# Epsilon in the row statistics, broadcast output rows, and block normalisation on GpSimd, in a four-layer graph kernel on eight cores

## The diff under test

The statistics of a row get three more numbers, behind the six that the chip's statistics instruction writes: two zeros and 128 times epsilon, so that the aggregation yields a variance with epsilon in it. The separate addition (`vare`) goes. The output rows of a block of layer 3 are made by a multiplication with a broadcast reciprocal and an addition over 128 columns, in place of four instructions over 32 columns. `block_norm` moves from DVE to POOL, behind the power on the same engine. The costs of the plan and its table of urgencies are new (the table is cut here), and the urgencies of the attention steps can now differ by layer.

```diff
--- before.py
+++ after.py
@@ -59,27 +59,27 @@
 TENSOR, SCALAR, VECTOR, GPSIMD = "tensor", "scalar", "vector", "gpsimd"
 COSTS = {
-    "score": {TENSOR: 0.22}, "turn": {TENSOR: 0.46}, "sum": {TENSOR: 1.06}, "ctx": {TENSOR: 0.45}, "ctxT": {TENSOR: 0.45},
-    "wo": {TENSOR: 0.9}, "x1T": {TENSOR: 0.24}, "up": {TENSOR: 0.9}, "down": {TENSOR: 0.88}, "rel": {TENSOR: 0.9},
-    "relout": {TENSOR: 0.88}, "y1T": {TENSOR: 0.26}, "s2": {TENSOR: 0.75}, "targets": {TENSOR: 0.95}, "targets3": {TENSOR: 0.5}, "wh": {TENSOR: 0.9},
-    "sum2": {TENSOR: 0.9}, "y2T": {TENSOR: 0.25}, "s3": {TENSOR: 0.75}, "h3": {TENSOR: 0.9}, "sum3": {TENSOR: 1.06},
+    "score": {TENSOR: 0.22}, "turn": {TENSOR: 0.48}, "sum": {TENSOR: 1.02}, "ctx": {TENSOR: 0.62}, "ctxT": {TENSOR: 0.58},
+    "wo": {TENSOR: 1.05}, "x1T": {TENSOR: 0.27}, "up": {TENSOR: 0.87}, "down": {TENSOR: 0.88}, "rel": {TENSOR: 0.86},
+    "relout": {TENSOR: 0.88}, "y1T": {TENSOR: 0.26}, "s2": {TENSOR: 0.88}, "targets": {TENSOR: 0.95}, "targets3": {TENSOR: 0.47}, "wh": {TENSOR: 0.93},
+    "sum2": {TENSOR: 1.0}, "y2T": {TENSOR: 0.25}, "s3": {TENSOR: 0.82}, "h3": {TENSOR: 0.9}, "sum3": {TENSOR: 1.02},
     "pv3T": {TENSOR: 0.12},
-    "exp": {SCALAR: 0.67}, "evac": {SCALAR: 0.52, VECTOR: 0.62}, "sums_out": {SCALAR: 0.52}, "ctxT_out": {SCALAR: 0.52},
+    "exp": {SCALAR: 0.66}, "evac": {SCALAR: 0.5, VECTOR: 0.61}, "sums_out": {SCALAR: 0.52}, "ctxT_out": {SCALAR: 0.52},
     "x1T_out": {SCALAR: 0.52}, "up_out": {SCALAR: 0.58, VECTOR: 0.66}, "split_hi": {SCALAR: 0.52},
     "split_mid": {SCALAR: 0.52},
     "rel_out": {SCALAR: 0.52, VECTOR: 0.62}, "y1T_out": {SCALAR: 0.52}, "wh_out": {SCALAR: 0.52}, "y2T_out": {SCALAR: 0.52},
-    "targets_out": {SCALAR: 0.52}, "prelu": {SCALAR: 0.65}, "pv3": {SCALAR: 0.17},
-    "qk_hi": {SCALAR: 0.65}, "qk_mid": {SCALAR: 0.6}, "qk_rest": {VECTOR: 0.7}, "qk_lo": {VECTOR: 0.63},
-    "b3w": {VECTOR: 0.2}, "prep": {TENSOR: 1.7}, "prep_out": {VECTOR: 1.0}, "qk": {TENSOR: 0.95}, "select": {TENSOR: 0.66}, "sym": {TENSOR: 0.52}, "load_adjT": {GPSIMD: 0.9},
+    "targets_out": {SCALAR: 0.52}, "prelu": {SCALAR: 0.62}, "pv3": {SCALAR: 0.17},
+    "qk_hi": {SCALAR: 0.65}, "qk_mid": {SCALAR: 0.55}, "qk_rest": {VECTOR: 0.7}, "qk_lo": {VECTOR: 0.63},
+    "b3w": {VECTOR: 0.2}, "prep": {TENSOR: 0.8}, "prep_out": {VECTOR: 1.0}, "qk": {TENSOR: 0.95}, "select": {TENSOR: 0.66}, "sym": {TENSOR: 0.52}, "load_adjT": {GPSIMD: 0.9},
     "select_out": {SCALAR: 0.52, VECTOR: 0.62}, "v": {TENSOR: 1.0},
     "v_out": {VECTOR: 0.6},
     "mask": {VECTOR: 0.62}, "bias0": {VECTOR: 0.62}, "ctx_out": {VECTOR: 0.6},
-    "wo_out": {VECTOR: 0.72}, "stats": {VECTOR: 0.8}, "center": {VECTOR: 0.53}, "norm": {VECTOR: 0.53},
+    "wo_out": {VECTOR: 0.72}, "stats": {VECTOR: 0.76}, "center": {VECTOR: 0.62}, "norm": {VECTOR: 0.55},
     "down_out": {VECTOR: 0.75},
     "split_rest": {VECTOR: 0.6}, "split_lo": {VECTOR: 0.6}, "rel_masks": {VECTOR: 0.6}, "relout_out": {VECTOR: 0.75},
-    "masks": {VECTOR: 1.4}, "s2_out": {VECTOR: 0.2}, "s3_out": {VECTOR: 0.37}, "h3_out": {VECTOR: 0.62},
-    "pv2": {VECTOR: 1.2}, "pv3_out": {VECTOR: 1.6}, "block_norm": {VECTOR: 0.27},
-    "rstd": {GPSIMD: 0.85}, "block_rstd": {GPSIMD: 0.5}, "residual0": {GPSIMD: 2.5},
+    "masks": {VECTOR: 1.4}, "s2_out": {VECTOR: 0.2}, "s3_out": {VECTOR: 0.3}, "h3_out": {VECTOR: 0.62},
+    "pv2": {VECTOR: 1.1}, "pv3_out": {VECTOR: 1.25}, "block_norm": {GPSIMD: 0.45},
+    "rstd": {GPSIMD: 0.75}, "block_rstd": {GPSIMD: 0.6}, "residual0": {GPSIMD: 2.5},
     "residual1": {GPSIMD: 1.25}, "residual2": {GPSIMD: 1.25}}
 HOP = 0.2
 RELEASE = {("qk", 0): 4.7, ("v", 0): 6.0, ("sym", 0): 10.2, ("b3w", 0): 17.0, ("qk", 1): 15.0, ("v", 1): 15.0, ("sym", 1): 32.0,
@@ -279,6 +279,11 @@
           "exp": ("seq", DEEP, "turn", 0), "turn": ("seq", 2, "evac", 0), "evac": ("seq", 0, None, 0)}
+def name_of(stage, n):
+
+    return f"{stage} of layer {n[0]}" if isinstance(n, tuple) and len(n) == 4 else stage
+
+
 def plan():
@@ -327,6 +332,7 @@
     while ready:
         best = None
         for step in ready:
+            stage, b, n = step
             more = limits(step)
             if more is None or any(s not in done for s in more):
                 continue
@@ -337,7 +343,8 @@
                     start = max(start, done[s] + hop)
                 if engine == VECTOR and step[0] == "evac":
                     start += SPARED
-                urgency = way_from(step) + URGENCY.get(step[0], 0.0) + URGENCY.get(f"{step[0]} {step[1]}", 0.0)
+                name = name_of(stage, n)
+                urgency = way_from(step) + URGENCY.get(name, 0.0) + URGENCY.get(f"{name} {b}", 0.0)
                 urgency += HASTE if step[1] == 0 else 0.0
                 key = (round(start / SLACK), -urgency, start + length)
                 if best is None or key < best[0]:
@@ -375,46 +382,55 @@
 URGENCY = {
...
-    "block_norm 0": 100.5, "block_norm 1": 53.5, "block_rstd": 23.5, "block_rstd 0": 157.5, "block_rstd 1": 223.5,
...
+    "b3w": 164.5, "b3w 0": -89, "b3w 1": 36, "bias0": 170.5, "bias0 0": 27, "bias0 1": 98.5, "block_norm": -59.5,
...
 SPARED = 0
-HASTE = 9
-SLACK = 0.114
+HASTE = -32
+SLACK = 0.042
 PLANNED, USES = plan()
...
@@ -514,8 +530,8 @@
         rel_sums = hT
         assert R == F
         t_s, u_s = each("t_s", [P, C, P]), each("u_s", [P, C, P])
-        stats, mv = each("stats", [P, C, 6]), each("mv", [P, C, 2])
-        vare, rstd = each("vare", [P, C]), each("rstd", [P, C])
+        stats, mv = each("stats", [P, C, 9]), each("mv", [P, C, 2])
+        rstd = each("rstd", [P, C])
         x1, x1T = sb("x1", [P, C, P]), sb("x1T", [P, N])
         y0, y0_rest, y0_parts = sb("y0", [P, C, P]), sb("y0_rest", [P, C, P]), sb("y0_parts", [P, 3, C, P], bf16)
         y1, y1T = each("y1_", [P, C, P]), [t[:] for t in xT_s]
@@ -666,6 +682,10 @@
                                     pattern=[[-1, P]], channel_multiplier=1).then_inc(pool_const, 1)
             load_adj(adj_s[0], adj[0], adj_loaded[0])
             nc.gpsimd.memset(half_neg[:], -0.5).then_inc(pool_const, 1)
+
+            for b in range(BATCH):
+                nc.gpsimd.memset(stats[b][:, :, 6:8], 0.0).then_inc(pool_const, 1)
+                nc.gpsimd.memset(stats[b][:, :, 8:9], P * EPS).then_inc(pool_const, 1)
             nc.gpsimd.memset(V[0][:], 1.0).then_inc(V_ones, 1)
             nc.gpsimd.memset(V[1][:], 1.0).then_inc(V_ones, 1)
             pool.dma_start(xT_s[1][:], xT[1]).then_inc(xT_loaded[1], 16)
@@ -673,7 +693,7 @@
             pool.wait_ge(parts_stored[0], 16 * 2 * 3)
             load_stack(pool, 0, STACK_HEADS[0][0], range(SHARED, 2 * PRODUCTS), stack_shared)
             load_adj(adj_s[1], adj[1], adj_loaded[1])
-            pool.wait_ge(pool_const, 3)
+            pool.wait_ge(pool_const, 3 + 2 * BATCH)
             def load_adjT_step(b, _n):
                 pool.wait_ge(*stack_ready(1, 1))
@@ -695,13 +715,19 @@
                 n, half = part
                 rows = chunks_of(half)
                 pool.wait_ge(ln_var[b], half_count(n, half))
-                nc.gpsimd.tensor_tensor(rstd[b][:, rows], vare[b][:, rows], half_neg[:, rows], ALU.pow).then_inc(ln_rstd[b], 1)
+                nc.gpsimd.tensor_tensor(rstd[b][:, rows], mv[b][:, rows, 1], half_neg[:, rows], ALU.pow).then_inc(ln_rstd[b], 1)
             def block_rstd_step(b, block_of):
                 n, c = block_of
                 pool.wait_ge(ln_var[b], ln_count(n, c))
-                nc.gpsimd.tensor_tensor(rstd[b][:, c:c + 1], vare[b][:, c:c + 1], half_neg[:, c:c + 1], ALU.pow)\
+                nc.gpsimd.tensor_tensor(rstd[b][:, c:c + 1], mv[b][:, c, 1:2], half_neg[:, c:c + 1], ALU.pow)\
                     .then_inc(ln_rstd[b], 1)
+
+            def block_norm_step(b, block_of):
+                n, c = block_of
+                pool.wait_ge(ln_rstd[b], ln_count(n, c))
+                nc.gpsimd.tensor_scalar((y2, y3)[n - WHOLE_LN][b][:, c, :], t_s[b][:, c, :], mv[b][:, c, 0:1],
+                                        rstd[b][:, c:c + 1], ALU.subtract, ALU.mult).then_inc(ln_out[b], 1)
             def residual1_step(b, _n):
                 pool.wait_ge(ln_out[b], ln_rows(0))
@@ -712,7 +738,7 @@
                 add_row(b, y0, w["relb"])
             steps = {"load_adjT": load_adjT_step, "residual0": residual0_step, "residual1": residual1_step, "residual2": residual2_step,
-                     "rstd": rstd_step, "block_rstd": block_rstd_step}
+                     "rstd": rstd_step, "block_rstd": block_rstd_step, "block_norm": block_norm_step}
             for stage, b, n in steps_of(GPSIMD):
                 steps[stage](b, n)
@@ -1259,27 +1285,21 @@
             def stats_step(b, part):
                 n, half = part
                 rows = chunks_of(half)
+                dve.wait_ge(pool_const, 3 + 2 * BATCH)
                 for c in range(C)[rows]:
-                    link(nc.vector.bn_stats(stats[b][:, c, :], u_s[b][:, c, :]))
```

(72 more changed lines are left out.)

## The program it belongs to

```python
def _layernorm(x, axis=-1, eps=1e-05):
    m = jnp.mean(x, axis=axis, keepdims=True)
    v = jnp.var(x, axis=axis, keepdims=True)
    return (x - m) / jnp.sqrt(v + eps)
...
    # layer 0: 8-head masked attention, inner norm, feed-forward 128-512-128, inner norm
    # layer 1: y = sum over 4 relations of (adj == r) @ x @ weight[r], + bias
    # layer 2: h = x @ W; softmax over j of leaky_relu(s1[i] + s2[j]) masked by adj > 0; attn @ h
    # layer 3: the same with 4 heads of 32 columns, masked by adj == 1
...
    x = _layernorm(x + _L0_gnn_ref(x, adj, ...), axis=-1)
    x = _layernorm(x + _L1_gnn_ref(x, ...), axis=-1)
    x = _layernorm(x + _L2_gnn_ref(x, adj, ...), axis=-1)
    x = _layernorm(x + _L3_gnn_ref(x, adj, ...), axis=-1)
    return x
```

## Where the time went without the edit

| what | us |
|---|---|
| median of 3 runs | 226.6 |
| their lowest and highest | 226.58, 226.88 |
| the profiled execution's own time | 225.99 |
| its span, from the first to the last instruction of the slowest core | 223.8 |
| PE busy | 194.3 (87%) |
| DVE busy | 178.4 (80%) |
| ACT busy | 162.2 (72%) |
| POOL busy | 45.4 (20%) |

### Profiler output for the unedited kernel

How to read it: one execution, slowest core, us unless ns; L and a number is a source line. 1 busy time by engine, 2 the same in 40 slices (tenths; PEclk the granted TensorE clock), 3 DMA queues, 4 the chain that set the end, 5 groups by cost and what they waited for, 6 DMA issues and landing times.

```text
span 223.8 us, 5314 instructions; the slowest of 8 cores (222.0 to 223.8 us)
## 1 busy us (share of the span) xinstructions
PE 194.3 (87%) x1842; PEld 137.7 (62%) x1866; DVE 178.4 (80%) x568; ACT 162.2 (72%) x314; POOL 45.4 (20%) x61
## 2 busy tenths in 40 slices
PE   7799798999899999989999975999988879767781
PEld 2346556777686688765776762667857658535460
DVE  7649899998999987993356699623799999899963
ACT  2556799788898994894225682038999999999970
POOL 8033020000056302220042037310120231010301
PEclk9999999999999999999999999799999999999997
DMA  3959963598649300000000000000000000000000
GB/s 94 174 150 122 181 151 97 61 131 146 119 153 126 61 3 3 1 4 0 0 3 1 3 0 1 0 3 0 0 3 13 13 3 0 15 12 0 15 15 23
DMA packets 8458, 10.64 MB, mean 48 GB/s; under 512 B 1296, under 2 KB 7184, under 8 KB 8432
## 3 DMA queue, kind: packets, MB, share of 16 engines
q1 hardware_dynamic: 5712, 7.02, 15.4%
q0 software_dynamic: 2432, 2.89, 9.1%
q10 hardware_dynamic: 288, 0.39, 0.5%
HBM read 10.30 MB, written 2.10 MB: 55 GB/s over the span
## 4 chain that ended last, share of the span: by engine, by line
PE 41%; DVE 19%; ACT 18%; issue 14%; DMA 4%; POOL 1%; DVEq 0%; POOLq 0%; ACTq 0%
PE work_ps L914 9%; PE tr_ps L805 8%; ACT probs L1064 7%; DVE masked L1233 6%; DMA adj_s<-adj_in 4%; ACT masked L1100 4%; PE acc_ps L818 3%; PE work_ps L885 3%; ACT probs L1059 3%; ACT probsT L1069 3%; DVE probsT L1239 3%; PE scores_ps L849 2%; PE work_ps L779 2%; PE work_ps L892 2%; PE scores_ps L892 2%
## 5 line engine op out<-in xcount | busy, mean ns | idle before, releaser
L805 PE MATMUL tr_ps<-ident,probs 128*128 128x128 f32 x416 | 63.6, 279 | 13.6 <-ACT probs L1064 7.2
L805 PEld LDWEIGHTS tr_ps<-ident,probs 128*128 128x128 f32 x416 | 46.0, 141 | 30.2 <-ACT probs L1064 17.1
L1069 ACT ACTIVATE probsT<-tr_ps 128x512 f32<-128x512 f32 x68 | 39.0, 593 | 10.5 <-PE tr_ps L805 10.2
L1059 ACT ACTIVATE probs<-masked,negmax 128x512 f32<-128x512 f32 x64 | 43.3, 716 | 2.6 <-DVE negmax L1233 2.6
L1233 DVE CUSTOM_DVE_ANT_0 masked<-scores_ps,bias 128x512 f32<-128x512 f32 x51 | 34.1, 685 | 7.3 <-PE scores_ps L849 3.3
L1100 ACT ACTIVATE masked<-masked,s_c 128x513 f32<-128x513 f32 x40 | 27.7, 720 | 2.4 <-DVE s_c L1355 2.2
L1064 ACT ACTIVATE probs<-masked 128x512 f32<-128x512 f32 x40 | 28.5, 717 | 0.2
L914 PE MATMUL work_ps<-stack,y_parts 128*128 128x512 bf16 x91 | 24.1, 395 | 2.8 <-ACT y_parts L1085 2.4
L1239 DVE COPY probsT<-tr_ps 128x512 f32<-128x512 f32 x36 | 24.3, 686 | 2.4 <-PE tr_ps L805 2.2
L1233 DVE CUSTOM_DVE_ANT_0 masked<-stack,adj_s 128x512 f32<-128x512 f32 x32 | 21.4, 687 | 6.0 <-issue 4.0
L698 POOL TENSOR_TENSOR rstd<-vare,half_neg 128x2 f32<-128x2 f32 x16 | 12.6, 785 | 62.1 <-DVE vare L1268 61.9
(11 more groups left out here) (173 smaller groups left out, 322.1 us busy)
## 6 DMA issues: line engine op xcount, KB each, us to landing
stack<-parts_d SPq DMA_DIRECT2D x42, 64.0 KB, 3.9
parts_d<-scratch SPq DMA_DIRECT2D x12, 128.0 KB, 3.6
adj_s<-adj_in POOLq DMA_DIRECT2D x2, 512.0 KB, 11.5
adjT_s<-adjT_in POOLq DMA_DIRECT2D x2, 512.0 KB, 8.1
rest_s<-rest_w_in SPq DMA_DIRECT2D x1, 960.0 KB, 7.8
more_s<-more_w_in SPq DMA_DIRECT2D x1, 514.0 KB, 11.9
x_s<-x_in SPq DMA_DIRECT2D x2, 256.0 KB, 9.7
out<-y SPq DMA_DIRECT2D x8, 64.0 KB, 1.5
```

The lines of the kernel that those rows point to most:

```text
L805: ins = nc.tensor.transpose(tr[t % 2][:, c * P:(c + 1) * P], probs[:, t % DEEP, c * P:(c + 1) * P], ident[:])
L1059: nc.scalar.activation(probs[:, t % DEEP, :], masked[:, t % DEEP, 0:N], ACT.Exp, bias=negmax[:, t:t + 1], scale=-1.0).then_inc(exp_done, 1)
L1069: nc.scalar.activation(probsT[:, t % TURNED_DEEP], chunks(tr[t % 2]), ACT.Copy).then_inc(evac_act, 1)
```

## Forecast, written ahead of the run

The prediction took ACT and DVE together to bound the late layers, with PE less busy. Its terms, -2.5 - 0.2 - 0.5 + 0.6 = -2.6 us, gave 224.0 us, between 220.6 and 227.6.

## On the chip

Change in run time: +0.83%.

The changed kernel takes 228.3 us in the median of 20 runs, the kernel before took 226.26 us beside it, also 20 runs. The ratio is 1.0083 with a 95% interval of 1.0064 to 1.0101; executions in which a whole die ran longer at a lower clock are left out of it. So the change makes the kernel slower by about 1.9 us. The profiled execution took 227.91 us, with a span of 225.8 us on its slowest core.

A forecast was written before the change was run, and what follows sets the result against it.

The forecast's parts named there:

- the prediction's sum: Whole kernel: -2.5 late stretch, -0.2 end, -0.5 halves' additions, +0.6 POOL's slower blocks on the way to layer 3: -2.6 us.
- the worth of the time taken from DVE: Behind layer 2's first sums: of 8.5 us leaving DVE, roughly 5 us where ACT and DVE are full; half gained, 2.5 us.
- The prediction's first step: Late layers, 166 to 205 us: ACT (38.6 us of 39) and DVE (36.2) bound together; DVE's freed time worth about half.
- 5.5 us for 16 normalisations: Block normalisations leaving DVE for POOL: 16 of 0.343 us each, counted as 5.5 us off DVE.
- The end: Very end: addition and its hop go, about 0.2 us less; last normalisation loses its hop but may be slower on POOL.
- The rival: Turn from layer 2 to 3: reshuffled order, PE waits on POOL's 16 normalisations, 3.2 us against 2.5, near 228.0; slower 0.22.

## Afterwards

### Why the prediction was wrong

The main cause of the measured outcome is the new order of the plan, not the new instructions. With the old tables put back and every new instruction kept, POOL's normalisation too, the kernel took 224.96 us beside 225.69 us (ratio 0.9962); with the new tables alone and every old instruction it took 232.14 us (1.0266). The change as a whole is at 1.0083, so the new order costs 1.2% on the new instructions and hides a gain of 0.4%. The step that failed first is this: the prediction's sum, 2.6 us faster, had terms for the instructions alone and none for the new tables, though it named them as the strongest way to a slower kernel. The second is the worth of the time taken from DVE, 2.5 us in the sum, which in the old order is a gain of 0.9 us for everything together.

**What the order costs, first: half clock on the slowest core.** In the changed kernel TensorE idles for about 2.5 us, ending between 131 and 134 us, while ACT copies its tiles out, and the granted clock then stood at 1.2 GHz for about 3.4 us on five of eight cores. On two of them it did so near 12 us too, and these were the slowest two, 225.8 and 225.7 us. The kernel before also has a gap of about 2.35 us, near 138 us, and four of its eight cores fell behind it. What the new order changes is how often the clock falls: over the executions counted, 109 of 144 core records of the changed kernel have a mean clock under 0.991, against 27 of 88 with the old order and the new instructions, and 81 of 256 for the kernel before; 28 of the 144 are even under 0.983, and none of the others. Within the changed kernel the median span is 222.6 us at a mean clock of 0.991 or more, 224.4 from 0.983 to 0.988 and 226.0 below 0.983, so 1.6 to 1.8 us a step. The time is that of the slowest core, so it pays for nearly every such stretch. Nine matmuls of zeros in that gap took the stretch off all eight profiled cores and brought the kernel from 1.0083 to 1.0036 of before. Why a gap of nearly the same length lowers the clock oftener in one order than in the other stays open. The prediction says nothing of the clock.

**Second: the freed time of DVE was spent, not gained.** The prediction's first step was that ACT and DVE bound the late stretch together, and that time taken from DVE is worth half of itself, since ACT would hand copies over. The plan did hand over 13 copies (49 on DVE for 36, 8.9 us), and DVE was as busy as before (179.2 us for 178.4). But the records of cores with a mean clock of 0.991 or more have a median span of 222.6 us in the changed kernel, 221.3 with the old order and the new instructions, and 221.6 and 221.7 for the kernel before on two chips: where the clock fell little, the new order also gives the whole gain back and up to 1 us more (with TensorE's gap filled: 222.8 us). Some of this may still be the clock, since no record of the changed kernel is above 0.995 and more than a quarter of the others is. Where the rest arises wasn't settled, nor was the hand-over of the 13 copies tried apart from the order. One candidate, graph 0 waiting for its layer 3 from 145 to 153 us, was tried by pulling those steps ahead: they came 2.7 us earlier, but graph 1 was held up, and the kernel got slower, 229.78 us. Another, three blocks that queue on DVE and POOL at the very end, is seen only in the trace: 0.46 us of waiting for the last rows.

**The worth of DVE's time was mis-read.** The prediction took half of what is freed in the late stretch, 2.5 us. In the old order the new instructions took DVE from 178.4 to 171.4 us, and the kernel gained 0.4%, some 0.9 us, about an eighth of the 7.0 us freed; without moving the normalisation it gained as much (0.9949) with DVE at 175.4 us. There ACT alone is full in the late stretch, 38.69 us of 39, and in a fixed order it hands no further copy to DVE (36 as before). In the new order, which fills DVE, the same instructions took DVE from 187.1 to 179.2 us and are worth 1.8%, some 4.1 us, about half of the 7.9 us, though part of that may be the clock. What an engine's time is worth depends on the order around it: the half came near in the new order, and in the old one it failed.

**What DVE loses was over-counted.** I added up the means of the rows, 5.5 us for 16 normalisations. In busy time their move freed 4.0 us (175.4 to 171.4), because neighbouring instructions overlap: the rows of all of DVE's groups add up to 196.0 us where the engine was busy for 175.4.

**The end.** I forecast 0.2 us less. From the last matmul to the last normalisation it took 2.58 us before and 3.19 us after. With the old order and the new instructions it took 2.84 us (216.22 to 219.06): the dropped addition does not pay for 0.80 us of normalisation on POOL where DVE took 0.35.

**The rival had the right table and the wrong mechanism.** I named the reshuffled order as the way to be slower, but through POOL's normalisations at the turn from layer 2 to layer 3. POOL's normalisation isn't the cause of the loss: with the normalisation back on DVE in the new order the kernel took 229.02 us, no less than the change as a whole. It isn't free either: in the old order cores at a mean clock of 0.991 or more took 221.3 us with it and 220.6 us without. That the rival's 228.0 us lies beside the measured 228.3 is luck: its own terms, 3.2 us lost and 2.5 gained on 226.6, make 227.3. And I gave a slower kernel a chance of 0.22, although the new table replaces the order of every engine, while the instructions free 7 us of one that did not bound alone.

### What to carry to other kernels

When a change comes with a new schedule, time the two apart, the old order with the new instructions and the new order with the old ones: here they had opposite signs. Freed time on an engine is worth what the order lets another engine do with it, here from about half of it to nothing. A program on many cores pays for its slowest one, so look at the clock of each core, and where the clock falls behind a gap of TensorE, try filling the gap with work that doesn't wait for what made it.

### What the runs showed of the hardware that wasn't expected

POOL is slower on a small block than its share of a large one. A normalisation of 128x128 took 0.80 us at its fastest, where an addition of 128x512, a simpler operation on four times as much, took 1.28 us; DVE needed 0.343 us for the block, so POOL took 2.3 times as long. The Trainium skill, "GPSIMD Engine Reference", in its opening, calls the Vector engine roughly 2 times faster for ordinary elementwise work; the trace agrees.

The same normalisation took up to 2.2 us. In the timeline of the changed kernel (core 0), POOL and then DVE:

```profile
143.84 2.21 POOL L729 TENSOR_SCALAR scratch<-t_s,mv,rstd 128x128 f32<-128x128 f32 x1
```

```profile
143.65 0.69 DVE L1367 TENSOR_TENSOR y_parts<-y_rest,y_parts 128x512 bf16<-128x512 f32 x1
144.26 1.29 DVE L1274 TENSOR_SCALAR stack<-adjT_s 128x2048 bf16<-128x2048 bf16 x2
```

Beside DVE copies out of PSUM it took 0.80 us, beside these it took 2.21. DVE pays too: the subtraction of 128x512 between two tiles of SBUF took 1163 ns in the mean of two for 682 before. The Trainium skill, "GPSIMD Engine Reference", section "Specifications", says that the two engines share SBUF interfaces and contend when DVE has two SBUF inputs or runs in a mode that uses both ports. Beside two masks of a tile (208.78 to 210.10 us, core 0), each with two inputs in SBUF, a normalisation took 1.83 us, so the trace agrees with the first; that the comparison of bf16 masks is of the second kind no run here isolates.

Before the last few us of an execution a single fall of the granted clock was alike wherever it was looked at: about 3.4 us at half of full speed, at 12, 100, 134, 140 or 184 us in one kernel or another, and on some cores of the same execution and not on others that ran the same program with the same gap.
